# A two-layer attention and expert kernel: b1 in the place of W1's last row, chain steps placed anew, VectorE normalising where a job runs alone

**Profiler page.** One profiled execution on the slowest core, in us unless ns is written; L12 is line 12 of the kernel. 1 busy time (PEld: TensorE's weight loads), 2 busy tenths in 40 slices (PEclk: granted clock), 3 DMA queues, 4 the chain that ended last, 5 costly groups with the idle time before them and its releaser, 6 DMA issues.

```text
span 464.7 us, 7646 instructions
## 1 busy us (share of the span) xinstructions
PE 382.8 (82%) x2795; PEld 314.2 (68%) x2795; DVE 304.2 (65%) x675; ACT 207.3 (45%) x461; POOL 140.4 (30%) x192
## 2 busy tenths in 40 slices
PE   0769875979896999799979997999799999998453
PEld 0523243877786888688868876888688988888132
DVE  1660746695795779568966896779668856756322
ACT  1110462635463556354645464556354645554212
POOL 0120764551271126112621162126112412410300
PEclk9965576899998999899989999999899999999665
DMA  8967111030344003500250026002500200400200
GB/s 277 326 141 150 36 50 51 13 80 10 99 92 50 10 23 64 63 10 22 56 71 8 25 47 81 11 21 60 67 13 13 34 12 13 92 1 12 44 1 11
DMA packets 31175, 26.27 MB, mean 57 GB/s; under 512 B 11442, under 2 KB 28794, under 8 KB 31138
## 3 DMA queue, kind: packets, MB, share of 16 engines
q1 hardware_dynamic: 29346, 21.99, 23.4%
q10 hardware_dynamic: 1792, 3.80, 2.4%
HBM read 9.00 MB, written 2.10 MB: 24 GB/s over the span
## 4 chain that ended last, share of the span: by engine, by line
PE 53%; DVE 14%; DMA 7%; issue 6%; ACT 3%; POOL 1%; SPq 1%; POOLq 0%; DVEq 0%
PE expert_out L682 6%; DMA second_q_stack<-second_negmax_T 6%; PE expert_out L683 5%; PE expert_out L684 5%; PE hidden L668 5%; PE hidden L669 4%; PE hidden L670 4%; PE gated_T L658 2%; DVE first_shift L966 2%; DVE reluL L1026 2%; PE first_misc L541 2%; DVE second_negmax L992 1%; PE first_scores L546 1%; PE second_misc L541 1%; PE second_scores L530 1%
## 5 line engine op out<-in xcount | busy, mean ns | idle before, releaser
L1026 DVE SCALAR_TENSOR_TENSOR reluL<-hidden,reluH 128x512 fp32r<-128x512 f32 x128 | 86.2, 684 | 16.6 <-ACT reluH L801 16.4
L801 ACT ACTIVATE reluH<-hidden 128x512 fp32r<-128x512 f32 x128 | 76.2, 597 | 41.7 <-PE hidden L670 40.6
L668 PE MATMUL hidden<-gated_H,w1H 128*128 128x256 f32 x256 | 80.6, 315 | 7.7 <-DVE reluL L1026 6.6
L682 PE MATMUL expert_out<-reluH,w2H 128*128 128x256 f32 x256 | 82.2, 321 | 0.1
L683 PE MATMUL expert_out<-reluL,w2H 128*128 128x256 f32 x256 | 73.2, 286 | 0.0
L684 PE MATMUL expert_out<-reluH,w2L 128*128 128x256 f32 x256 | 73.0, 285 | 0.0
L669 PE MATMUL hidden<-gated_L,w1H 128*128 128x256 f32 x256 | 72.7, 284 | 0.0
L670 PE MATMUL hidden<-gated_H,w1L 128*128 128x256 f32 x256 | 72.4, 283 | 0.0
L1207 POOL TENSOR_TENSOR gated_tok<-xn,gate_w 128x256 f32<-128x256 f32 x64 | 40.5, 642 | 64.1 <-PE gated_T L658 59.7
L668 PEld LDWEIGHTS hidden<-gated_H,w1H 128*128 128x128 f32 x256 | 49.0, 191 | 15.1 <-issue 11.7
L682 PEld LDWEIGHTS expert_out<-reluH,w2H 128*128 128x128 f32 x256 | 49.7, 194 | 7.2 <-issue 4.8
(11 more groups left out here) (225 smaller groups left out, 745.7 us busy)
## 6 DMA issues: line engine op xcount, KB each, us to landing
first_q_stack<-mask_rows SPq DMA_DIRECT2D x8, 512.0 KB, 5.4
first_q_stack<-first_q_split SPq DMA_DIRECT2D x24, 128.0 KB, 5.6
second_q_stack<-second_q_split SPq DMA_DIRECT2D x24, 128.0 KB, 5.6
first_exp<-w_dram ACTq DMA_DIRECT2D x2, 512.0 KB, 7.7
w_stage<-w_dram ACTq DMA_DIRECT2D x2, 512.0 KB, 10.3
second_exp<-w_dram ACTq DMA_DIRECT2D x2, 512.0 KB, 13.4
first_q_mask<-mask_rows SPq DMA_DIRECT2D x16, 64.0 KB, 2.0
second_q_stack<-mask_rows SPq DMA_DIRECT2D x2, 512.0 KB, 4.6
```

The source lines that it names most:

```text
L668: nc.tensor.matmul(o, w1H[:, e, cols], xH[:, e % 2, :], start=True, stop=False)
L682: nc.tensor.matmul(y_ps, w2H[:, e, cols], rH[e % 2][:, c, :], start=False, stop=False)
L801: nc.scalar.activation(rH[e % 2][:, c:c + 2, :].rearrange("p c t -> p (c t)"), hp[c // 2][:, :], ACT.Relu).then_inc(s_rH, 1)
L1026: nc.vector.scalar_tensor_tensor(rL[e % 2][:, c:c + 2, :].rearrange("p c t -> p (c t)"), hp[c // 2][:, :], 0.0, rH[e % 2][:, c:c + 2, :].r ...
```

**Old kernel.**

| what | before |
|---|---|
| median of three runs | 468.82 us |
| the profiled execution | 466.68 us |
| its span in the profile | 464.7 us |
| TensorE busy | 382.8 us (82%) |
| TensorE weight loads busy | 314.2 us (68%) |
| VectorE busy | 304.2 us (65%) |
| ScalarE busy | 207.3 us (45%) |
| GpSimd busy | 140.4 us (30%) |
| start of the first expert matmul (L668) | 81.1 us |
| start of the last product of the hidden layer (L670) | 423.3 us |
| TensorE busy, and its granted clock, in 20 to 40 us | 15.82 us, 0.66 |
| the same in 40 to 60 us | 17.74 us, 0.50 |
| the same in 224 to 272 us | 42.90 us, 0.96 |
| the same in 445 to 465 us | 8.97 us, 0.59 |
| landing of the mask's transfer into the stack of queries, L366 (median) | 5.4 us |

**Computes.**

```python
x = x + _L0_xattn_ref(_layernorm(x), ctx_1024, ctx_1024, ...)   # 16 heads of 8, 64 keys
x = x + _L0_ffn_ref(_layernorm(x), Wg, bg, W1, b1, W2, b2)
x = x + _L1_xattn_ref(_layernorm(x), ctx_1024, ctx_1024, ...)
x = x + _L1_ffn_ref(_layernorm(x), W_r, W_k, W_v, mu_r, mu_k)

# _L0_ffn_ref, with E, D, H = 8, 128, 512
probs = jax.nn.sigmoid(x_flat @ Wg + bg)
weights = probs * (probs > 0.5)
h = jax.nn.relu(jnp.einsum('td,edh->eth', x_flat, W1) + b1[:, None, :])
expert_out = jnp.einsum('eth,ehd->etd', h, W2) + b2[:, None, :]
combined = jnp.einsum('te,etd->td', weights, expert_out)
```

**Patch.** The layer-0 norm no longer adds 1 to its channels: it writes 127 channels, and the 128th is a constant 1. The channels sum to zero, so the last channel is minus the sum of the others; W1's last row is subtracted from the other 127 and b1 stands in its place, and Wg and bg are treated alike. TensorE now makes for each expert only the short fp32r matmul, which spreads W1's last row over the partitions. In the jobs of kinds 0 and 3 (the first two and the last) VectorE normalises from mean and reciprocal deviation in two instructions, where before VectorE formed the shift and ScalarE normalised. GpSimd's subtraction for W2's low part is made in two halves. All slot tables are new; those of ScalarE, VectorE and GpSimd are left out below.

```diff
 FIRST_FFN = 64
-TURN_GATED = (-8, -4, 4, 14, 19, 28, 35, 44)
-FORM_GATED = (-4, 0, 3, 4, 13, 20, 23, 33)
-HIGH_GATED = (-10, -8, 9, 13, 15, 28, 35, 46)
-LOW_GATED = (-9, -1, 8, 14, 22, 28, 32, 46)
-PE_EXPERTS = 65
-ACT_EXPERTS = 56
-DVE_EXPERTS = 64
-
-PE_AT = (dict(count=-7, turn0=-3, query=-2, by_query=(18, 18, 18, 20), turn_max=26, by_key=(30, 30, 35, 36), values=38,
-              project=45, turn1=50, logits=55, turn_gates=57),
-         dict(count=-1, turn0=2, query=5, by_query=(15, 16, 19, 19), turn_max=22, by_key=(28, 29, 30, 30), values=37,
-              project=44, turn1=56, logits=57, turn_gates=62),
-         dict(turn0=3, query=5, by_query=(9, 12, 15, 16), turn_max=20, by_key=(25, 27, 27, 29), values=31, project=37,
-              turn1=49, mix_rk=54, mix_v=57),
-         dict(turn0=9, query=35, by_query=(40, 51, 53, 62), turn_max=63, by_key=(73, 76, 81, 91), values=92,
-              project=101, turn1=106, mix_rk=114, mix_v=125))
...
-SP_AT = (dict(stack_keys=-2, stack_mask=-2, stack_queries=1, stack_max=18),
-         dict(stack_keys=-38, stack_mask=1, stack_queries=8, stack_max=12),
-         dict(stack_keys=-6, stack_mask=7, stack_queries=13, stack_max=19, store=70),
-         dict(stack_keys=4, stack_mask=4, stack_queries=11, stack_max=65, store=113))
-PE_PREP = dict(keys0=-16, values0=-1, means=2, fold=(6, 6, 6, 6, 11, 12, 19, 24), keys1=75, values1=82)
...
-JOB_TABLE = [(0, 0, 0, -1, 0), (0, 1, 1, 10, 0), (0, 2, 0, 76, 1), (1, 0, 1, 133, 2), (0, 3, 0, 140, 1),
-             (1, 1, 1, 197, 2), (0, 4, 0, 204, 1), (1, 2, 1, 261, 2), (0, 5, 0, 268, 1), (1, 3, 1, 325, 2),
-             (0, 6, 0, 332, 1), (1, 4, 1, 389, 2), (0, 7, 0, 396, 1), (1, 5, 1, 453, 2), (1, 6, 0, 517, 2),
-             (1, 7, 1, 595, 3)]
+TURN_GATED = (-14, -8, 3, 11, 20, 26, 33, 43)
+FORM_GATED = (-8, -3, 8, 21, 37, 44, 49, 51)
+HIGH_GATED = (-13, -2, 5, 11, 21, 28, 32, 40)
+LOW_GATED = (-14, 0, 5, 8, 20, 25, 36, 44)
+PE_EXPERTS = 67
+ACT_EXPERTS = 64
+DVE_EXPERTS = 66
+PE_AT = (dict(count=-168, turn0=-120, query=-104, by_query=(-78, -69, -62, -59), turn_max=-51, by_key=(-31, -30, -18,
+              -14), values=-7, project=13, turn1=41, logits=45, turn_gates=58),
+         dict(count=3, turn0=8, query=14, by_query=(21, 21, 23, 25), turn_max=28, by_key=(35, 36, 38, 39), values=41,
+              project=48, turn1=58, logits=62, turn_gates=65),
+         dict(turn0=2, query=5, by_query=(10, 10, 12, 13), turn_max=16, by_key=(24, 24, 26, 27), values=31,
+              project=39, turn1=51, mix_rk=58, mix_v=61),
+         dict(turn0=-168, query=-165, by_query=(-151, -144, -130, -89), turn_max=-82, by_key=(-79, -73, -71, -68),
+              values=-46, project=-38, turn1=-36, mix_rk=-36, mix_v=-17))
...
+SP_AT = (dict(stack_keys=-113, stack_mask=-79, stack_queries=-53, stack_max=-17),
+         dict(stack_keys=-34, stack_mask=3, stack_queries=22, stack_max=22),
+         dict(stack_keys=-17, stack_mask=-13, stack_queries=8, stack_max=20, store=64),
+         dict(stack_keys=-157, stack_mask=4, stack_queries=-84, stack_max=-83, store=-9))
+PE_PREP = dict(keys0=-237, values0=-195, means=-168, fold=(-141, -141, -101, -99, -85, -53, -35, -21), keys1=101,
+                values1=113)
...
+JOB_TABLE = [(0, 0, 0, -5, 0), (0, 1, 1, 35, 0), (0, 2, 0, 74, 1), (1, 0, 1, 137, 2), (0, 3, 0, 138, 1), (1, 1, 1,
+             201, 2), (0, 4, 0, 202, 1), (1, 2, 1, 265, 2), (0, 5, 0, 266, 1), (1, 3, 1, 329, 2), (0, 6, 0, 330, 1),
+             (1, 4, 1, 393, 2), (0, 7, 0, 394, 1), (1, 5, 1, 457, 2), (1, 6, 0, 521, 2), (1, 7, 1, 769, 3)]
...
         self.n, self.before = len(same), same[-1] if same else None
+        self.alone = kind in (0, 3)
+        self.shifted = sum(not j.alone for j in same)
...
-        def gate_mean():
-
-            pe.wait_ge(s_const, 1)
-            nc.tensor.matmul(hp[1][:, 0:E], mean_w[:, :], wg[:, :], start=True, stop=True).then_inc(s_wgp, 1)
-
-        def first_bias(e):
-
-            if e % 2 == 0:
-                pe.wait_ge(s_ld[f"w1_{e // 2}"], 16)
+        def last_row(e):
+
             if e == 0:
                 pe.wait_ge(s_sel, 1)
-                pe.wait_ge(s_b1, 3)
+                pe.wait_ge(s_last, 2)
                 pe.wait_ge(s_mf2, 1)
-                pe.wait_ge(s_wg, 2)
+                pe.wait_ge(s_vf, 2)
+                pe.wait_ge(s_bo, 1)
             wait_past(pe, s_folded, e - 3)
-            nc.tensor.matmul(fold_banks[e % 4], mean_w[:, :], w1_raw[e // 2][:, e % 2, :], start=True, stop=False)
-            nc.tensor.matmul(fold_banks[e % 4], sel[0:B1_ROWS, e, :], b1, start=False, stop=True).then_inc(s_fold_ps, 1)
+            nc.tensor.matmul(fold_banks[e % 4], sel[0:LAST_ROWS, e, :], last, start=True, stop=True).then_inc(s_fold_ps, 1)
...
         def normalise(j, i, dst):
             c = sets[j.set]
-            act.wait_ge(c.s_shift, 2 * j.n + i + 1)
+            act.wait_ge(c.s_shift, 2 * j.shifted + i + 1)
             if i and j.layer == 0:
                 wait_past(act, s_xw, E * (j.b - 1))
+            width = P - 1 if i and j.layer == 0 else P
             for h in range(TH):
-                o = nc.scalar.activation(dst[:, h, :], x[:, j.b, h, :], ACT.Identity, bias=c.shift[:, h:h + 1],
+                o = nc.scalar.activation(dst[:, h, 0:width], x[:, j.b, h, 0:width], ACT.Identity, bias=c.shift[:, h:h + 1],
                                          scale=c.rstd[:, h:h + 1])
...
-            if p == t["norm0"]:
+            if p == t["norm0"] and not j.alone:
...
         def gate_weights():
-            nc.vector.scalar_tensor_tensor(wg_all[:, :], bg[:, :], 1.0 / D, wg[:, :], ALU.mult, ALU.add).then_inc(s_wg, 1)
-            dve.wait_ge(s_wg, 1)
-            dve.wait_ge(s_wgp, 1)
-            nc.vector.tensor_tensor(wg_all[:, :], wg_all[:, :], hp[1][:, 0:E], ALU.subtract).then_inc(s_wg, 1)
-
-        def fold_first_bias(e):
-            raw = w1_raw[e // 2][:, e % 2, :]
+            nc.vector.tensor_tensor(wg[0:P - 1, :], wg[0:P - 1, :], wg_last[0:P - 1, :], ALU.subtract).then_inc(s_wg, 1)
+
+        def fold_last_row(e):
+            raw = w1_raw[e // 2][0:P - 1, e % 2, :]
+            if e % 2 == 0:
+                dve.wait_ge(s_ld[f"w1_{e // 2}"], 16)
             dve.wait_ge(s_fold_ps, e + 1)
-            nc.vector.tensor_tensor(raw, raw, fold_banks[e % 4], ALU.subtract).then_inc(s_folded, 1)
-
-        def bias_rows():
+            nc.vector.tensor_tensor(raw, raw, fold_banks[e % 4][0:P - 1, :], ALU.subtract).then_inc(s_folded, 1)
+
+        def last_rows():
             dve.wait_ge(s_ld["const"], 16)
-            first, second = (id_vm[0:B1_ROWS, o:o + E].rearrange("p (e f) -> p e f", f=1).broadcast_to([B1_ROWS, E, P]) for o in (0, 32))
-            nc.vector.tensor_tensor(sel[0:B1_ROWS, :, :], first, second, ALU.add).then_inc(s_sel, 1)
-            dve.wait_ge(s_ld["b1"], 16)
-            nc.vector.tensor_scalar(b1_s, b1_raw, -1.0 / D, None, ALU.mult).then_inc(s_b1, 1)
-            dve.wait_ge(s_b1, 1)
-            nc.vector.tensor_copy(b1, b1_s).then_inc(s_b1, 1)
-            dve.wait_ge(s_b1, 2)
-            nc.vector.tensor_tensor(b1[32:B1_ROWS, :], b1_s[32:B1_ROWS, :], b1[32:B1_ROWS, :].bitcast(F32),
-                                    ALU.subtract).then_inc(s_b1, 1)
+            first, second = (id_vm[0:LAST_ROWS, o:o + E].rearrange("p (e f) -> p e f", f=1).broadcast_to([LAST_ROWS, E, P]) for o in (0, 32))
+            nc.vector.tensor_tensor(sel[0:LAST_ROWS, :, :], first, second, ALU.add).then_inc(s_sel, 1)
+            dve.wait_ge(s_ld["last"], 16)
+            nc.vector.tensor_copy(last, last_raw).then_inc(s_last, 1)
+            dve.wait_ge(s_last, 1)
+            nc.vector.tensor_tensor(last[32:LAST_ROWS, :], last_raw[32:LAST_ROWS, :], last[32:LAST_ROWS, :].bitcast(F32),
+                                    ALU.subtract).then_inc(s_last, 1)
...
         def shift(j, i):
             c = sets[j.set]
             dve.wait_ge(c.s_rstd, 2 * j.n + i + 1)
-            o = nc.vector.scalar_tensor_tensor(c.shift[:, :], c.mv[:, :, 0], -1.0, c.rstd[:, :], ALU.mult, ALU.mult)
-            if i == 1 and j.layer == 0:
-                o.then_inc(s_t1, 1)
-                dve.wait_ge(s_t1, j.b + 1)
-                o = nc.vector.tensor_scalar(c.shift[:, :], c.shift[:, :], 1.0, None, ALU.add)
-            o.then_inc(c.s_shift, 1)
+            wait_past(dve, c.s_tok, 2 * j.n + i)
+            nc.vector.scalar_tensor_tensor(c.shift[:, :], c.mv[:, :, 0], -1.0, c.rstd[:, :], ALU.mult, ALU.mult).then_inc(c.s_shift, 1)
+
+        def normalise(j, i, dst):
+
+            c = sets[j.set]
+            dve.wait_ge(c.s_rstd, 2 * j.n + i + 1)
+            width = P - 1 if i and j.layer == 0 else P
+            for h in range(TH):
+                o = nc.vector.tensor_scalar(dst[:, h, 0:width], x[:, j.b, h, 0:width], c.mv[:, h, 0:1], c.rstd[:, h:h + 1],
+                                            ALU.subtract, ALU.mult)
+            o.then_inc(c.s_tok, 1)
...
                 mask_now(j)
```

(128 more changed lines are left out.)

5 lines of the change are left out of this document (removed).

**Outcome.** Faster: a run takes 11.0% less time than it did.

| what | before | after |
|---|---|---|
| median of four runs | 468.55 us | 416.18 us |
| ratio, with its 95% interval | | 0.890 (0.883 to 0.896) |
| the profiled execution, and its span | 466.68, 464.7 us | 416.21, 414.4 us |
| TensorE busy | 382.8 us (82%) | 352.1 us (85%) |
| start to the first expert matmul | 81.1 us | 72.8 us (8.3 less) |

The last four lines split the spans by two kinds of events: the first expert matmul (81.1 and 72.8 us) and the additions of the experts to x (the first at 124.67 and 111.52 us, the last at 428.84 and 377.98 us). The four differences sum to the 50.3 us of the spans; 42.6 us of them lie in the feed-forwards. Medians in this document are of all runs and ratios of the fast runs alone, as some executions of one kernel are some per cent slower than the others.

A forecast was written before the change was run, and what follows sets the result against it. TensorE was taken as the limit, at half clock before the first expert matmul and busy about 43 of every 48 us in the feed-forwards; the last job is a chain of short steps. 468.8 - 12 - 5 - 1 = 451 us, range 440 to 461.

The forecast's parts named there:

- TensorE loses 20.6 us in eight waits for the maxima: Feed-forwards: TensorE loses 20.6 us in eight waits for the maxima sent into the second stack of queries.
- Eight slots instead of five put about 2.2 us more between turning the maxima and using them, and that removes most of the wait: Feed-forwards, layer-1 jobs: new tables give eight slots instead of five, about 2.2 us more, removing most of the wait.
- Part of the wait moves to other waits and to VectorE, so 5 us: Feed-forwards: the order is tight, part of the wait moves to other waits and VectorE, leaving a 5 us gain.
- The eight long matmuls lie on the path, so 12 us: Start: dropping eight mean matmuls of 2.04 us, 16.3 us on the path, brings back 12 us.
- the scores could start near 36 us: Start: the first job's mask lands 5.4 us after issue at 30.06 us, so scores could start near 36, not 46.03.
- VectorE's normalisation saves 0.5 us twice at the end: End: it replaces a shift, a 0.38 us hand-over and ScalarE's pass, about 0.5 us twice, 1 us.
- The way to the other side: Feed-forwards: late layer-0 jobs add a 2.5 us wait in each of eight, 476 us; slower by over 0.5%: chance 0.07.

**Why the prediction was wrong.**

The time fell by 52 us where 18 us were forecast (451 us, with a range of 440 to 461). The main cause is the order of the steps in the feed-forwards: with the order of before put back from the second feed-forward on, and all else left as changed, the changed kernel took 452.07 us instead of 416.18. The largest single part is one place in SyncE's queue: with only the maxima sent ahead of the other job's queries, the kernel before took 445.48 us instead of 467.39 (ratio 0.958, 0.952 to 0.964), and with only that place turned back the changed kernel took 442.03 us, 25.9 us more. Each step of the forecast stands below in bold, with what the runs showed.

- **TensorE loses 20.6 us in eight waits for the maxima.** Right, and the starting point of the gain. The six of these waits that lie between 128 and 416 us of the trace come to 16.5 us, five of them 2.9 to 3.5 us long; of the other two, one of 1.2 us lies in the start and one of 2.9 us in the last job, where the changed kernel still waits 3.8 us.
- **Eight slots instead of five put about 2.2 us more between turning the maxima and using them, and that removes most of the wait.** This step failed. The slots gave 0.7 us: before, TensorE had 3.2 us of other work between turning the maxima and waiting for them (233.80 to 236.98 us), and in the changed kernel it has 3.9 us (206.87 to 210.75 us) and then uses them without a wait. What removed the wait is SyncE's order. Before, three transfers of 128 KB for the other job were issued just ahead of the 16 KB of maxima (232.47 and 234.82 us), and the maxima could be used only at 240.08 us, 5.3 us after issue; issued ahead of the three, they were there in time. With that order alone changed in the kernel before, its five slots were enough: TensorE used the maxima 3.3 us after turning them, without a wait. With it alone turned back in the changed kernel, the eight slots were not: five waits of 3.0 to 3.2 us came back. The trace of before shows the issues and the late use, and the step read only the slots.
- **Part of the wait moves to other waits and to VectorE, so 5 us.** This is the term that was mis-sized: the feed-forwards gave 42.6 us (4.9 up to the first addition of the experts and 37.7 from there to the last). The wait did not move: the largest that TensorE has left from 113 to 364 us is 0.6 us, and VectorE, which has 35 us of work in a period, still fits into one of 40.3 us. The wait was also priced without what follows it: behind 3.1 us of idle time TensorE ran at half clock (0.50 from 241.5 to 244.9 us), and when twelve matmuls with no use were put into that wait, the clock stayed at 1.00 and the period fell from 47.0 to 45.5 us with the maxima no sooner there. So a wait with the half clock behind it cost about 3.1 + 1.5 = 4.6 us, and swapping the queue's order took the period from 47.0 to 42.5 us.
- **The rest of the feed-forwards' gain was not seen.** From 42.5 to 40.3 us a period: with the maxima ahead of the queries, the kernel before still waits 0.88 us for the low part of a hidden layer and 0.82 us for the masked queries in a period; in the changed kernel these are 0.33 and 0.16 us. That is 1.2 of the 2.2 us; the remaining 1.0 us (0.6 us less busy time of TensorE, 0.4 us of small gaps) was not traced further. The last two feed-forwards went from 36.2 and 35.0 to 34.1 and 31.9 us, 5.2 us together, of which 3.9 us are idle time of TensorE; with the old order put back they took 36.3 and 35.0 us again. In the first feed-forward 3.1 of the 4.9 us are idle time of TensorE. Which step's move brought these was not separated; for the first feed-forward it is not the matmuls of the preparation, since with their time put back that stretch stays at 38.7 us.
- **The eight long matmuls lie on the path, so 12 us.** Right in kind, too large in size: the first expert matmul moved from 81.1 to 72.8 us, 8.3 us, and putting the matmuls' time back moved it by 8.7 us. Two other kernels with the same start as the one before, that with the maxima first and that with the wait filled, began their first expert matmul at 79.1 and 78.3 us: their granted clock was 0.94 from 42 to 57 us and 0.93 from 42 to 50 us, where it stayed at 0.50 before. So the size is known only to some 3 us. The step inside it that failed is that the scores could start near 36 us. They started at 41.37 us: the new order lets VectorE form the mask later (its transfer is issued at 35.32 us instead of 30.06), and ScalarE's copy of the queries that the scores read ended only at 41.11 us. TensorE is then busy only 5.55 of the 20 us from 20 to 40 us, so its work no longer sets the pace there.
- **VectorE's normalisation saves 0.5 us twice at the end.** Of the last job's two norms, the second saved 0.46 us (1.12 us to 0.66 us); the first saved nothing (from the end of its reciprocal deviation to the transposes 1.26 us before, 1.51 us after). The end as a whole took 36.4 instead of 35.9 us, which says little, as the two other kernels with the end of before (maxima first, wait filled) took 36.6 and 36.7 us. Against the saving stands the last job's own wait for the maxima: they could be used 3.4 us after issue (389.86 to 393.26 us) instead of 2.4 (440.64 to 443.07 us). SyncE sent that job's keys only behind the store of the job ahead of it, 5.3 us after the last addition instead of 0.1 us, so that keys and queries were issued right up to the maxima; that this made them late was not tested.
- **The way to the other side**, a new wait of 2.5 us before each layer-0 job's feed-forward, did not occur: the largest wait of TensorE from 113 to 364 us is 0.6 us.

**What to carry to other kernels.**

When an engine waits for a small transfer, look at what was issued just ahead of it on the same queue before asking how much time lies between its issue and its use; moving 16 KB ahead of 384 KB in five places gained some 20 us here. Price an idle stretch of TensorE with the half clock behind it, read from the matmul spacing and the granted clock of the next few microseconds. And where the limiting engine has idle time and the others have room, an order that removes a wait can return all of it, as here: do not discount it without naming the wait that would take its place.

**What the runs showed of the hardware that was not expected.**

The fall of the clock is not the same each time for the same wait. In the kernel before, the period from 265.3 to 310.8 us keeps a clock of 1.00 behind a wait of 3.0 us and takes 45.5 us; the other four, with waits of 2.9 to 3.5 us, have 0.96 and take 46.5 to 47.1 us. In the changed kernel with the old order of the feed-forwards put back, a wait of 3.1 us and two of 2.6 us left the clock at 1.00 (periods of 46.1, 45.0 and 44.9 us), while two of 2.7 us were followed by a fall to 0.96 (46.6 us). The rise differs too: with the same start, the clock from 42 to 57 us was 0.50 in the kernel before and 0.94 with the maxima first, where an fp32 product of the preparation took about 1.1 us instead of 2.05. What decides it in each case was not tested.
